# Asking for Wk and the first context tiles on ScalarE's DMA queue, beside SyncE's first x

### What does this kernel compute?

```python
x = x + xattn(_layernorm(x), ctx, Wq, bq, Wkv, bkv, Wo, bo)
x = x + ffn(_layernorm(x), W, mask)

q = (query @ Wq + bq).reshape(B, L, NKV, G, HDIM)
k_, v_ = jnp.split(kv @ Wkv + bkv, 2, axis=-1)
scores = jnp.einsum('blkgd,bmkd->bkglm', q, k) * scale
attn = jax.nn.softmax(scores, axis=-1)
o = jnp.einsum('bkglm,bmkd->blkgd', attn, v).reshape(B, L, NHEAD * HDIM)
return o @ Wo + bo
```

### What does the change do?

Five requests, Wk of head 0 and the four tiles of the first context group, are taken out of SyncE's first loads and put at the head of ScalarE's program, ahead of its wait for the first square root (the one that brings in its table). The semaphores stay the same.

```diff
                 for j in range(NT):
                     sp.dma_start(x_stage[:, j, :], x_groups[0, :, j, :]).then_inc(x0_loaded[j], 16)
-                sp.dma_start(wk_stage, wk_heads[0]).then_inc(wk_loaded, 16)
-                for k in range(KT):
-                    sp.dma_start(ctx_staged(0, k), ctx_tiles[k, 0]).then_inc(ctx0_loaded[k], 16)
                 sp.dma_start(wq_stage[:, :, 0:2 * HD], wq_heads[0, :, :, 0:2 * HD]).then_inc(q01_loaded, 16)
...
+            act.dma_start(wk_stage, wk_heads[0]).then_inc(wk_loaded, 16)
+            for k in range(KT):
+                act.dma_start(ctx_staged(0, k), ctx_tiles[k, 0]).then_inc(ctx0_loaded[k], 16)
             act.wait_ge(root_set, 1)
             nc.scalar.activation(root[:, :], root[:, :], ACT.Sqrt).then_inc(root_left, 1)
```

### What does the profiler show before the change?

One profiled execution on the slowest core, in us unless ns is written; L12 is line 12 of the kernel. 1 busy time (PEld: TensorE's weight loads), 2 busy tenths in 40 slices (PEclk: granted clock), 3 DMA queues, 4 the chain that ended last, 5 costly groups with the idle time before them and its releaser, 6 DMA issues.

```text
span 1077.3 us, 15778 instructions
## 1 busy us (share of the span) xinstructions
PE 1059.7 (98%) x5836; PEld 900.0 (84%) x5836; DVE 790.0 (73%) x1354; ACT 536.2 (50%) x1036; POOL 242.3 (22%) x197
## 2 busy tenths in 40 slices
PE   6999999999999999999999999999999999999999
PEld 5888888888888888878888888888888888888887
DVE  7776766777756767877976776667776676778994
ACT  5553645455353645446564453546454364545420
POOL 3431504013040502215143040403112050401200
PEclk9999999999999999999999999999999999999999
DMA  7620301102020211112342120202102030110222
GB/s 224 215 79 1 108 2 49 39 29 78 0 88 0 68 39 30 40 59 88 139 168 76 31 78 1 88 0 68 39 10 78 0 107 0 50 49 1 79 98 98
DMA packets 45831, 67.17 MB, mean 62 GB/s; under 512 B 4064, under 2 KB 18144, under 8 KB 45792
## 3 DMA queue, kind: packets, MB, share of 16 engines
q1 hardware_dynamic: 45792, 66.64, 18.6%
HBM read 60.34 MB, written 6.29 MB: 62 GB/s over the span
## 4 chain that ended last, share of the span: by engine, by line
PE 91%; DVE 4%; ACT 2%; DMA 1%; POOL 1%; issue 1%; SPq 0%; DVEq 0%; ACTq 0%
PE ps L956 80%; PE ps L1028 5%; PE ps L1039 4%; PE ps L967 1%; POOL wo_lo L341 1%; DMA scoresT<-wkv 1%; DVE scoresT L746 1%; DVE xT_lo L669 0%; DMA x_stage<-x 0%; DVE probs L779 0%; DVE row_sum L769 0%; ACT wo_hi L437 0%; DVE acc L807 0%; ACT pT_hi L437 0%; DVE probs L753 0%
## 5 line engine op out<-in xcount | busy, mean ns | idle before, releaser
L341 POOL TENSOR_TENSOR wo_lo<-wo_stage,wo_hi 128x512 fp32r<-128x512 f32 x64 | 80.9, 1296 | 618.8 <-ACT wo_hi L437 618.8
L956 PE MATMUL ps<-wo_hi,o_hi 128*128 128x512 f32 x512 | 201.0, 393 | 2.4 <-DVE scoresT L746 1.4
L956 PE MATMUL ps<-xT_hi,wq_hi 128*128 128x512 f32 x508 | 201.2, 396 | 0.0
L956 PE MATMUL ps<-wo_lo,o_hi 128*128 128x512 f32 x512 | 199.7, 390 | 0.0
L956 PE MATMUL ps<-wo_hi,o_lo 128*128 128x512 f32 x512 | 199.4, 389 | 0.0
L956 PE MATMUL ps<-xT_lo,wq_hi 128*128 128x512 f32 x508 | 198.0, 390 | 0.0
L956 PE MATMUL ps<-xT_hi,wq_lo 128*128 128x512 f32 x508 | 197.6, 389 | 0.0
L670 DVE SCALAR_TENSOR_TENSOR q_lo<-ps,bias_now,q_hi 128x512 fp32r<-128x512 f32 x128 | 93.8, 748 | 98.1 <-ACT q_hi L437 97.9
L746 DVE TENSOR_TENSOR scoresT<-ps,scoresT 64x512 f32<-64x512 f32 x128 | 88.0, 688 | 79.8 <-ACT scoresT L437 77.3
L437 ACT ACTIVATE q_hi<-ps,bias_now 128x512 fp32r<-128x512 f32 x128 | 85.6, 688 | 85.9 <-PE ps L956 82.9
L956 PEld LDWEIGHTS ps<-wo_hi,o_hi 128*128 128x128 f32 x512 | 96.4, 188 | 22.7 <-issue 2.1
(11 more groups left out here) (109 smaller groups left out, 2010.4 us busy)
## 6 DMA issues: line engine op xcount, KB each, us to landing
wo_stage<-wo SPq DMA_DIRECT2D x16, 1024.0 KB, 5.4
wq_stage<-wq SPq DMA_DIRECT2D x15, 1024.0 KB, 5.5
scoresT<-wkv SPq DMA_DIRECT2D x16, 256.0 KB, 2.7
probs<-wkv SPq DMA_DIRECT2D x8, 512.0 KB, 3.3
acc<-x SPq DMA_DIRECT2D x4, 1024.0 KB, 5.8
x_stage<-x SPq DMA_DIRECT2D x3, 1024.0 KB, 5.5
wo_stage<-ctxT SPq DMA_DIRECT2D x8, 256.0 KB, 5.2
ctx_stage<-ctxT SPq DMA_DIRECT2D x8, 256.0 KB, 3.8
```

Source lines behind the costliest of these rows:

```text
L341: return nc.gpsimd.tensor_tensor(lo, stage, f32(hi), ALU.subtract)
L956: mm = nc.tensor.matmul(o, a, b, start=(3 * n + i == 0), stop=(3 * n + i == last))
```

### How fast was the old version?

| | |
|---|---|
| median of 3 runs | 1078.38 us (1077.96 to 1080.49) |
| profiled execution | 1079.13 us, span 1077.3 us |
| TensorE busy | 1059.7 us, 98% of the span |
| VectorE, ScalarE, GpSimd busy | 790.0 us, 536.2 us, 242.3 us |
| granted TensorE clock | 0.998 of full speed |
| the hardware DMA queue | 66.64 MB, 18.6% of the 16 transfer engines |
| chain of waits, by engine | PE 91%, DVE 4%, ACT 2%, DMA 1% |

### What was expected?

The prediction took TensorE to bound the kernel (98% busy) except at the start, where the chain runs through x. A 1.7 us delay of x, carried through, gave 1078.4 + 1.7 = 1080.1 us, range 1078.2 to 1082.2.

### Did it help?

About level: a run takes 0.31% more time than it did.

The kernel with the change took 1081.76 us (median of 9 runs, 1079.83 to 1082.75) against 1078.38 us (median of 9 runs, 1076.25 to 1080.49). The ratio is 1.0031, 95% interval 1.0019 to 1.0042, so it is slower by about 3.3 us (2.0 to 4.5). The profiled execution has a span of 1080.5 us, against 1077.3 us before.

The account below looks back on a forecast made before the run.

Parts of the forecast that it names:

- the change saves nothing: At the start: TensorE does not wait for Wk and context loads, so having them earlier saves nothing on the path.
- x is delayed by the loads that now run beside it: While x lands: 1.31 MB on a second queue takes transfer time from x, costing 1.7 us carried to the end.
- the border of 0.3%: Whole kernel time: chances were faster by over 0.3% 0.03, within 0.3% 0.81, slower by over 0.3% 0.16.
- The head start: Start of ScalarE's queue: if its 1.28 us table load stays ahead of its requests, x loses nearer 1 us.
- The share: Transfer engines while x lands: with equal shares x ends after about 2.1 MB, 0.7 MB later, or 2.5 us.
- later requests: SyncE's queue behind x: its requests come about 2.4 us earlier, which nothing on the path needs.

### Why was the prediction right in kind and half the size?

What it got right:

- It forecast that the change saves nothing. Wk and the context are needed only behind x: ScalarE splits them only after the square root of x's variance, and TensorE's program has the transposes of x first. After the change the 0.81 us wait for a context tile was gone, and TensorE still waited for the normalized x only, until 13.40 us.
- It forecast that x is delayed by the loads that now run beside it, and that the delay goes through to the end. x's last tile came 3.34 us later, and 1,050 us further on the last block of matmuls still started 3.24 us later.

What was off is the size. The forecast was 1.7 us and 1080.1 us; measured were 3.3 us (2.0 to 4.5) and 1081.76 us, inside the range of 1078.2 to 1082.2 us but close to its end. That it lies inside is owed to the width of the range more than to the sum. The ratio of 1.0031 is just past the border of 0.3%, on the side that the forecast had given 0.16; its interval (1.0019 to 1.0042) lies on both sides. Two terms of the sum failed:

- The head start. The forecast weighed in a case in which ScalarE's table load of 1.28 us stays ahead of its requests, so that x goes first and loses only 1 us. The 1.7 us lie about halfway between that and 2.5 us for equal shares. But the change puts the requests ahead of the square root that brings in the table: the first request left ScalarE at 0.74 us, the first of x left SyncE at 0.75 us, and the table load ran at 3.34 us.
- The share. With equal shares the forecast let x end when 2.1 MB have moved, 0.7 MB more than the 1.41 MB that it took for the kernel before. Measured were 2.35 MB, and 1.34 MB in the kernel before: there x was complete at 6.68 us, and the 1.41 MB were counted to 7 us. The queues did share evenly, 1.16 MB for SyncE's and 1.19 MB for ScalarE's, but 0.11 MB of SyncE's half were its later requests, which the forecast let come earlier without a cost. So 1.19 MB of ScalarE's 1.31 MB went ahead of x's last packet. At the 293 GB/s of that stretch the difference of 1.01 MB is 3.4 us, the whole of the delay; the mean rate was 287 GB/s before, so slower transfers are no part of it.

The main cause is thus: transfer engines that were 95.6% busy until x had landed were given another 1 MB to move before x's last tile, and x stands at the head of the chain. Runs on the chip show it from both sides. With the five requests still on ScalarE's queue, but sent only after x's second tile had landed, and SyncE's later ones only after x, 1.06 MB had moved when x was there (by 6.05 us), and the kernel took 1078.85 us, ratio 1.0006 (0.9997 to 1.0015). With all of them on SyncE's one queue ahead of x, 2.80 MB had moved when x was there at 11.19 us, and the kernel took 1082.43 us, ratio 1.004 (1.0028 to 1.0052). So neither the second queue nor the place in ScalarE's program is the cost, but the bytes that move ahead of x's last. Of the five loads it is the context that costs: with the context alone on ScalarE's queue the last statistics of x started at 10.48 us and the kernel took 1083.23 us; with Wk alone x's statistics ended 0.12 us later than before and it took 1079.13 us. The Trainium skill, in "DMA: Bandwidth & Descriptors", section "Issuing engines are not separate DMA queues", says that loads started by different engines run on the same 16 transfer engines, and that a second issuer saves only issue time. These traces agree: until x was there the two queues of the kernel after moved 293 GB/s and the one queue of the kernel before 287 GB/s; with the context alone on the second queue it was 309 GB/s, with all loads on one queue and x last 305 GB/s.

What stays open: with the context alone on ScalarE's queue x's last statistics started later (10.48 us) than with the context and Wk there (10.04 us), one profile each. More had moved by then, 2.61 against 2.35 MB, because SyncE's requests behind x had moved 0.51 MB instead of 0.11 MB; why they got ahead of x's last packets is not shown. The ratios of the two kernels to the kernel before, 1.0045 (1.0032 to 1.0058) and 1.0031 (1.0019 to 1.0042), have intervals that overlap.

### What carries over to other kernels?

The second DMA queue gave its loads no bandwidth of their own here: the transfer engines were 95.6% busy before the change, and 1.19 MB that was asked for beside x moved ahead of x's last packet. Before moving a load forward, find in the trace which load the first waiting engine waits for; if it is another one and the transfer engines are busy, expect that one to be delayed. Asking in the order of need on one queue was here no slower than holding the later loads back until x had landed (ratio 1.0006, 0.9997 to 1.0015), because what x won the context lost.

### What did the runs show of the hardware that was not expected?

Some packets took three times as long. In the kernel after, from 5 to 6 us:

```profile
q10 hardware_dynamic: 58, 0.11, 93.2%
q1 hardware_dynamic: 2, 0.00, 2.8%
```

That is 0.932 x 16 us / 58 = 257 ns for a packet, among the first 120 or so of the context's 512, and x stood nearly still. In the run with the context alone on ScalarE's queue, from 5 to 8 us, it was 0.520 x 48 us / 304 = 82 ns. A second queue is not needed for it: with the context ahead of x on SyncE's one queue, from 3 to 4 us, it was 1.470 x 16 us / 92 = 256 ns on average (26 of the 92 are shorter packets, and the time of packets that overlap counts twice):

```profile
q1 hardware_dynamic: 92, 0.14, 147.0%
```

What makes these packets slow was not tried.

The first matmuls of a run can go at half speed in one profile and not in another. The chain with Wk alone on ScalarE's queue:

```profile
13.80 1.71 PE ps L981 x4
15.51 1.02 PE ps L984 x4
```

The four matmuls at L981 took 0.43 us each, in the kernel before 0.94 us / 4 = 0.235 us, with no wait among them. 512 columns in 0.43 us is a column in 0.83 ns, as at 1.2 GHz. The clock column of the profile gives full speed, but the trace has no record of the clock there yet: its first, of full speed, begins at 15.59 us in this run, after the four, and at 13.11 us in the kernel before, ahead of them. These two rows are 0.87 us longer than in the kernel before. Whether the change or chance brought it, one profile cannot say: the row at L981 took 1.52 us with all loads on one queue and x last, and 0.93 us in the kernel after.

The clock also fell in some executions later on. Windows of the kernel before (window in us, its length, busy us and count by engine, granted clock, DMA share, GB/s):

```profile
58.50:60.50 2.00, 0.00 (x0) 0.00 (x0) 1.99 (x4) 2.00 (x4) 0.79 (x2) 1.00 0.50 178
61.00:64.00 3.00, 3.00 (x16) 3.00 (x15) 1.51 (x3) 2.12 (x5) 3.00 (x3) 0.50 0.42 164
```

and of the run with Wk alone on ScalarE's queue:

```profile
59.60:61.60 2.00, 0.00 (x0) 0.00 (x0) 1.99 (x4) 2.00 (x4) 0.83 (x2) 1.00 0.44 131
62.00:65.00 3.00, 3.00 (x22) 2.78 (x21) 2.00 (x3) 2.67 (x6) 3.00 (x3) 1.00 0.54 211
```

TensorE sits idle for the same 2 us in both. In one the granted clock is 0.50 afterwards (1.2 GHz), in the other it stays at full speed (2.4 GHz). The 16 matmuls that follow took 3.51 us in the first and 2.18 us in the second, 1.33 us less:

```profile
60.55 3.51 PE ps L1028 x16
```

```profile
61.64 2.18 PE ps L1028 x16
```

So the execution with Wk alone was slower at its first matmuls and faster here, and its span, 1076.8 us, is shorter than the 1077.3 us of the kernel before. Executions of the kernel after show a mean clock of either 0.998 (1081.87 to 1082.75 us) or 1.000 (1079.83 to 1081.76 us); so a part of the spread of 3 us among runs of one kernel goes with this, and a difference of 1 us is better read from the chain than from two spans. The loss of 3.3 us does not hang on it: at a mean clock of 0.998 the average of the kernel after is 1082.26 us and that of the 23 runs of the kernel before 1079.10 us, at 1.000 they are 1080.97 and 1077.62 us, which is 3.2 and 3.3 us.
